# A 128x512 tile's turn, moved from TensorE to VectorE, in a two-branch graph convolution with LayerNorm

## The edit

TensorE's `turn`, and its semaphore, are gone. VectorE turns the tile at its step 13, behind `a_lo` of group 13, with 16 transposes of 32 partitions x 128 elements (four blocks of 32x32 each) into a new tile `turned_sb` in SBUF; each LayerNorm step behind it moves on by one step of the group loop. In the last chunk the turn also stands at step 13, in front of `a_lo` 14 and 15. TensorE's wait ahead of the tail is for `merged_ready` instead of `y_ready`.

```diff
--- before.py
+++ after.py
@@ -37,7 +37,8 @@
 FIRST_LAGS = [0] * 13 + [1, 2, 3]
 LAST_LAGS = [3] * 12 + [4, 5, 6, 6]
 BY_SLOT = 4
-NORM_STEP = 13
+TURN_STEP = 13
+QUAD = 32
 EARLY = (4, 2, 0)
 WARM = 8
 
@@ -103,6 +104,7 @@
         resid_lo = sb("resid_lo", [P, COLS], F32R)
         merged_sb = sb("merged_sb", [P, COLS])
         y = sb("y", [P, COLS])
+        turned_sb = sb("turned_sb", [P, COLS])
         normed = sb("normed", [P, COLS])
         zeros = sb("zeros", [P, COLS], F32R)
         ident = sb("ident", [P, P])
@@ -172,7 +174,7 @@
         rows_half_done = [sem(f"rows_half_done{half}") for half in range(2)]
         merge_done = sem("merge_done")
         merged_ready = sem("merged_ready")
-        rows_done = sem("rows_done")
+        turned_ready = sem("turned_ready")
 
         y_ready = sem("y_ready")
         stats_ready = sem("stats_ready")
@@ -350,13 +352,6 @@
                 if b == 1:
                     last.then_inc(merge_done, 1)
 
-            def turn(m):
-                pe.wait_ge(merged_ready, m + 1)
-                for j in range(TILES):
-                    last = nc.tensor.transpose(turned[:, j * P:(j + 1) * P], merged_sb[:, j * P:(j + 1) * P],
-                                               ident[:, :])
-                last.then_inc(rows_done, 1)
-
             def rows_residual(half):
 
                 cols = columns(half)
@@ -390,8 +385,6 @@
                 if s == 9:
                     merge(0, m)
                     merge(1, m)
-                if s == 11:
-                    turn(m)
 
             def chunk(c, m, lags, after=lambda left: None):
                 behind = 0
@@ -426,13 +419,12 @@
             keep_warm(spare, WARM)
             chunk(0, None, FIRST_LAGS)
             pe.wait_ge(w_lo_ready, 1)
-            pe.wait_ge(ident_ready, 1)
             pe.wait_ge(resid_lo_ready, 1)
             pe.wait_ge(ident_r_ready, 1)
             with pe.Fori(1, LAST) as c:
                 chunk(c, c - 1, LAGS)
             chunk(LAST, LAST - 1, LAST_LAGS, early_layers)
-            pe.wait_ge(y_ready, LAST)
+            pe.wait_ge(merged_ready, LAST)
             for half in range(2):
                 rows_residual(half)
             for half in range(2):
@@ -535,7 +527,7 @@
                     take_layer((g - 6) % 2, m, (g - 6) // 2)
                 if g == 12:
                     take_merged(m)
-                if g == NORM_STEP + 2:
+                if g == TURN_STEP + 2:
                     deviation(m)
 
             for k in range(2):
@@ -561,7 +553,7 @@
                     mlp_step(c - 1, g)
             for g in range(GROUPS):
                 a_high(LAST, g)
-                if g < NORM_STEP:
+                if g < TURN_STEP:
                     mlp_step(LAST - 1, g)
             take_acc(0, LAST)
             take_layer(0, LAST, 0)
@@ -615,9 +607,21 @@
                 high_h(b, m, n)
                 low_h(b, m, n)
 
+            def blocks(tile, quadrant, k):
+
+                return tile[quadrant * QUAD:(quadrant + 1) * QUAD, :].rearrange(
+                    "p (t k a) -> p t k a", t=TILES, k=P // QUAD)[:, :, k, :]
+
+            def turn(m):
+
+                dve.wait_ge(merged_ready, m + 1)
+                for d in range(P // QUAD):
+                    for r in range(P // QUAD):
+                        nc.vector.transpose(blocks(turned_sb, r, d), blocks(merged_sb, d, r)).then_inc(turned_ready, 1)
+
             def residual(m):
-                dve.wait_ge(rows_done, m + 1)
-                nc.vector.tensor_tensor(y[:, :], turned[:, :], x1_sb[:, bass.ds(m * COLS, COLS)],
+                dve.wait_ge(turned_ready, (m + 1) * (P // QUAD) ** 2)
+                nc.vector.tensor_tensor(y[:, :], turned_sb[:, :], x1_sb[:, bass.ds(m * COLS, COLS)],
                                         ALU.add).then_inc(y_ready, 1)
 
             def statistics(j, rows):
@@ -680,12 +684,14 @@
             def norm_step(m, step):
 
                 if step == 0:
+                    turn(m)
+                elif step == 1:
                     residual(m)
                     dve.wait_ge(y_ready, m + 1)
                     for j in range(TILES):
                         statistics(j, y)
                     dve.wait_ge(stats_ready, (m + 1) * TILES)
-                elif step == 1:
+                elif step == 2:
                     for j in range(TILES):
                         variance(j)
                 else:
@@ -703,8 +709,10 @@
                     split_h(1, m, 0)
                 if 6 <= g < 6 + 2 * LAYERS:
                     split_h((g - 6) % 2, m, (g - 6) // 2 + 1)
-                if g >= NORM_STEP:
-                    norm_step(m, g - NORM_STEP)
+                if g >= TURN_STEP:
+                    norm_step(m, g - TURN_STEP)
+                if g == GROUPS - 1:
+                    norm_step(m, GROUPS - TURN_STEP)
 
             first_x_high()
             x_low(0, 0)
@@ -729,13 +737,13 @@
 
             for g in range(GROUPS):
                 a_low(LAST, g)
-                if g < NORM_STEP:
+                if g <= TURN_STEP:
                     mlp_step(LAST - 1, g)
             split_h(0, LAST, 0)
-            norm_step(LAST - 1, 0)
             norm_step(LAST - 1, 1)
+            norm_step(LAST - 1, 2)
             split_h(0, LAST, 1)
-            norm_step(LAST - 1, 2)
+            norm_step(LAST - 1, 3)
             split_h(0, LAST, 2)
             take_last_layer()
             for l in range(LAYERS):
```

## The computation

```python
def conv(x, a, eps, W, b):                 # three layers
    ax = a @ x
    h = ax + (1.0 + eps[0]) * ax
    for i in range(3):
        h = relu(h @ W[i].T + b[i])
    return h
out1, out2 = conv(x, adj, eps1, W1, b1), conv(x2, adj, eps2, W2, b2)
merged = concatenate((out1, out2), axis=1) @ Wm.T + bm
out = layernorm(x + merged, axis=-1)
```

## The kernel as it stood

| what | value |
|---|---|
| median of 3 runs | 411.02 us (410.86 to 411.31) |
| profiled execution: its own time, its span | 411.39 us, 409.7 us |
| busy TensorE, VectorE, ScalarE | 401.8 us (98%), 257.3 us (63%), 202.2 us (49%) |
| TensorE's share of the chain that ended last | 96% |
| mean granted TensorE clock | 0.997 of full speed |

### Profiler output for the unedited kernel

How to read it: one execution, slowest core, us unless ns; L and a number is a source line. 1 busy time by engine, 2 the same in 40 slices (tenths; PEclk the granted TensorE clock), 3 DMA queues, 4 the chain that set the end, 5 groups by cost and what they waited for, 6 DMA issues and landing times.

```text
span 409.7 us, 5182 instructions
## 1 busy us (share of the span) xinstructions
PE 401.8 (98%) x1781; PEld 331.4 (81%) x1781; DVE 257.3 (63%) x410; ACT 202.2 (49%) x247; POOL 15.0 (4%) x24
## 2 busy tenths in 40 slices
PE   7999999999999999999999999999999999999994
PEld 5888888888888888888888888888888888888883
DVE  3988776368563876619666296644866368663364
ACT  4875654456444554446443464435654355344122
POOL 1005300000000000000000000000000000000000
PEclk9999999999999999999999999999999999999998
DMA  7998685238543485435844268441864438641000
GB/s 268 392 412 317 213 282 176 104 117 315 160 156 105 164 294 174 154 102 175 288 132 154 95 224 262 154 154 51 289 206 156 142 100 289 201 154 51 2 26 26
DMA packets 23033, 74.12 MB, mean 181 GB/s; under 512 B 2608, under 2 KB 4016, under 8 KB 23024
## 3 DMA queue, kind: packets, MB, share of 16 engines
q1 hardware_dynamic: 21744, 71.51, 51.3%
q0 software_dynamic: 560, 1.84, 1.2%
q10 hardware_dynamic: 720, 0.66, 0.5%
HBM read 71.90 MB, written 2.10 MB: 181 GB/s over the span
## 4 chain that ended last, share of the span: by engine, by line
PE 96%; DMA 2%; DVE 1%; ACTq 0%; ACT 0%; issue 0%; DVEq 0%
PE acc L317 27%; PE acc L316 27%; PE acc L315 27%; PE mlp L343 2%; PE mlp L342 2%; PE mlp L341 2%; DMA x_in<-x 2%; PE merged L343 1%; PE merged L342 1%; PE merged L341 1%; PE turned L356 1%; PE acc L328 1%; PE acc L331 1%; PE acc L335 1%; PE spare L370 0%; ACTq L210 0%
## 5 line engine op out<-in xcount | busy, mean ns | idle before, releaser
L315 PE MATMUL acc<-a_hi,x_hi 128*128 128x512 f32 x496 | 193.6, 390 | 0.0
L317 PE MATMUL acc<-a_lo,x_hi 128*128 128x512 f32 x496 | 193.1, 389 | 0.0
L316 PE MATMUL acc<-a_hi,x_lo 128*128 128x512 f32 x496 | 193.0, 389 | 0.0
L602 DVE TENSOR_TENSOR a_lo<-a_in,a_hi 128x1024 fp32r<-128x1024 f32 x124 | 151.7, 1237 | 57.1 <-ACT a_hi L463 55.6
L463 ACT CAST a_hi<-a_in 128x1024 fp32r<-128x1024 f32 x124 | 128.0, 1049 | 30.6 <-DMA a_in<-adj_t 29.4
L317 PEld LDWEIGHTS acc<-a_lo,x_hi 128*128 128x128 f32 x496 | 93.1, 188 | 19.4
L316 PEld LDWEIGHTS acc<-a_hi,x_lo 128*128 128x128 f32 x496 | 93.1, 188 | 19.2
L315 PEld LDWEIGHTS acc<-a_hi,x_hi 128*128 128x128 f32 x496 | 93.1, 188 | 19.1
L483 ACT ACTIVATE h<-mlp,params_sb 128x512 f32<-128x512 f32 x44 | 30.4, 691 | 87.6 <-PE mlp L343 87.6
L607 DVE CAST h_hi<-h 128x512 fp32r<-128x512 f32 x59 | 25.1, 426 | 59.9 <-ACT h L483 52.9
L611 DVE TENSOR_TENSOR h_lo<-h,h_hi 128x512 fp32r<-128x512 f32 x59 | 40.9, 693 | 2.0
(11 more groups left out here) (78 smaller groups left out, 169.1 us busy)
## 6 DMA issues: line engine op xcount, KB each, us to landing
a_in<-adj_t SPq DMA_DIRECT2D x124, 512.0 KB, 4.0
a_in<-adj_t SPq DMA_DIRECT2D x8, 256.0 KB, 5.8
out<-normed POOLq DMA_DIRECT2D x7, 256.0 KB, 3.9
x_sb<-x SPq DMA_DIRECT2D x6, 256.0 KB, 5.9
x_in<-x SPq DMA_DIRECT2D x6, 256.0 KB, 5.7
w_in<-wts SPq DMA_DIRECT2D x1, 512.0 KB, 6.9
x_sb<-x ACTq DMA_DIRECT2D x2, 128.0 KB, 4.6
x_in<-x ACTq DMA_DIRECT2D x2, 128.0 KB, 5.3
```

What stands on the lines that cost most here:

```text
L315: nc.tensor.matmul(acc[b][:, :], xh, ah, start=(t == 0), stop=False)
L316: nc.tensor.matmul(acc[b][:, :], xl, ah, start=False, stop=False)
L317: last = nc.tensor.matmul(acc[b][:, :], xh, al, start=False, stop=(t == T - 1))
L602: nc.vector.tensor_tensor(a_lo[:, s, :], a_in[:, g % LOADS, :], a_hi[:, s, :].bitcast(F32), ALU.subtract).then_inc(a_lo_ready, 1)
```

## Forecast, written ahead of the run

The prediction took TensorE to bound the kernel, its matmuls following without a gap. Its sum was 411.0 - 3.1 + 0.7 = 408.6, rounded up to 408.8 us for small slips, with a range of 407.9 to 413.0.

## Measured

Slower: a run takes 2.6% more time than it did.

| | before | after |
|---|---|---|
| median | 410.94 us (410.58 to 411.31, 6 runs) | 421.95 us (420.60 to 422.86, 6 runs) |
| ratio | | 1.0264, 95% interval 1.0242 to 1.0285: slower |
| profiled execution, span | 411.39 us, 409.7 us | 420.95 us, 419.3 us |

Of the six runs after the change three took 420.60 to 421.48 us at a mean granted clock of 0.997, and three took 422.42 to 422.86 us at 0.993; the profiled execution is of the first three.

What follows compares the result with a forecast made beforehand.

Steps and rivals of the forecast that it cites:

- What the change takes from TensorE: On TensorE, the four transposes of a turn no longer issue: 0.44 us saved a turn, 3.1 us for seven turns.
- What decides is when `a_lo` of group 15 is done, against TensorE's step 14: In six chunks, VectorE would finish it at 188.6, TensorE wanting it at about 188.9: 0.3 us to spare.
- A transpose put at 0.21 us: On VectorE, each of 16 transposes priced from the four statistics, 0.88 us together: 3.4 us for a turn.
- No wait in six passes, 0.7 us in the last chunk: TensorE at step 14 would not wait for `a_lo` 15 in six chunks, and about 0.7 us in the last.
- The way to the other side that the prediction named: Transposes of 0.30 us, turn 4.8 us: step 14 waits 1.1 us in six chunks, 2.1 last; slower by over 0.2%: 0.26.

## Review

### Why the prediction was wrong

The main cause: a transpose of 32 x 128 float32 on VectorE takes 0.333 us from start to start, so the 16 of a turn take 5.3 us, and `a_lo` of groups 14 and 15 (the low parts of `adj` that VectorE makes, and for which TensorE waits at its step 14) stand behind them. TensorE waited 11.1 us in seven places, where it had waited for none of this before. With the same 16 transposes and the LayerNorm steps placed behind `a_lo` of group 15, those waits were gone, and the kernel took 407.34 us instead of 421.95.

Point by point:

- **What the change takes from TensorE, put at 0.44 us a turn and 3.1 us in all: right, a little small.** With the turn on VectorE behind `a_lo` 15, a pass took 48.96 us against 49.44 before, 0.48 us less, or 3.4 us for seven turns. The whole kernel was 3.9 us faster than before (407.34 against 411.2 us); the rest lies in its first 81 us (0.5 us shorter in its trace), which differ by 0.8 us between two executions of the changed kernel too.
- **What decides is when `a_lo` of group 15 is done, against TensorE's step 14: right.** Halving the number of transposes, in the same place, took the waits away, with a turn of 2.6 us (407.82 us). Moving on the LayerNorm steps alone, with the turn still on TensorE, changed nothing (411.07 us).
- **A transpose put at 0.21 us, after the LayerNorm's statistics of the same length: this step failed.** The statistics are 0.28 us long and start 0.2 us apart: they overlap. The transposes are 0.30 us long and start 0.333 us apart: they do not. The turn was therefore 5.3 us and not 3.4, past the 3.7 us that a loop pass has to spare. That spare time is what lies between the end of `a_lo` 13 (181.1 in the fourth chunk) and the time when TensorE wants `a_lo` 15 (188.9), less 4.1 us for VectorE's other work there; two traces bear it out, with TensorE 1.59 us late behind a turn of 5.30 us and 0.54 us late behind one of 4.24 us.
- **No wait in six passes, 0.7 us in the last chunk: wrong by that term, nearly alone.** (The 0.7 should read 0.8, by the times that it was taken from, 383.9 and 384.7.) With 5.3 us in its place, the same sum has `a_lo` 15 done at 181.1 + 5.3 + 4.1 = 190.5, 1.6 us late, and 2.7 us late in the last chunk: 411.0 - 3.1 + 6 x 1.6 + 2.7 = 420.2 us. The profiled execution took 420.95. The sum had no term for the matmuls behind a wait, which come more slowly at first: 1.59 us of delay became 1.76 us lost in a pass. Net of the 0.48 us saved, a pass lost 1.27 us and the last chunk 2.3.
- **The way to the other side that the prediction named, transposes of 0.30 us and so 416.6 us, was the right mechanism** and still too small a price. The range ended at 413.0, below that time, although the one number on which all hung had no row, and by the prediction's own sum 0.02 us more for a transpose was enough to start the waits.

The price of a transpose is mostly fixed. With 64 elements instead of 128, 16 transposes took 4.24 us (0.267 us each), and the kernel 413.76 us, in one run: 0.20 us for the instruction and 1.04 ns for an element, by these two lengths. The Trainium skill, page "VectorE: DVE Perf Modes", section "The TRN2 errata — SBUF-src ops pay a fixed extra latency per instruction", says that on VectorE such a fixed cost is exposed between instructions, so that many small tiles pay it many times. The trace agrees in that each transpose has a fixed part, 0.20 of 0.333 us; that this part is the latency which the page means, no run here shows. The Trainium skill, on that page, section "The three transpose paths", says that VectorE turns 32x32 blocks only; here that shows as 16 instructions in place of four.

Of 11.0 us between the medians, the traces show 9.6. Of the remaining 1.4 us, 0.4 us is the kernel before, whose profiled execution took 411.39 us and its median 410.94, and 1.0 us belongs to longer executions of the changed kernel: three of six took 422.4 to 422.9 us, at a mean granted clock of 0.993 in place of 0.997, and none of them has a trace. Two further runs of it took 420.50 and 421.42 us. The mean clock alone does not settle it, as runs of the kernel before at 0.995 and 0.999 took 410.86 and 411.64 us. Whether the waits bring the lower clock stays open.

### What to carry to other kernels

When work moves from the bounding engine to one that is idle a third of the time, ask what stands behind it in that engine's order, and by when the bounding engine wants it: here 3.7 us of spare time stood against 5.3 us, and placing the same work two groups later turned a loss of 2.6% into a gain of 0.9%. For a price without a row of its own, take the duration of the nearest rows as well as their distance, and see at which price the forecast flips; where it flips between the two, the range must hold both sides.

### What the runs showed of the hardware

Transposes of 32 partitions on VectorE came one by one: 302 ns for 128 elements with the next start at 333 ns, and 236 ns for 64 elements with the next at 267 ns. Statistics of 128 elements in the same kernels start 0.2 us apart at a duration of 0.28 us. Each of the 16 transposes writes another group of 32 partitions than the one before it, while the statistics use all 128; whether that or the operation itself keeps the transposes apart, no run here shows. After a wait of 1.44 us TensorE's next matmul took 0.50 us and the second one came after 0.34 us instead of 0.227, at a granted clock of 1.00, and counted over 18 matmuls the wait and the slow ones behind it cost a pass 1.76 us (5.85 us from 190.79 to the start of the eighteenth, less 18 x 0.227).
